# Local attention interleaved with the expert mixture's first product, one Trainium2 chip, 8 cores

## The diff under test

The stages moe, l0attn and ln1 become one stage, mix. Attention now runs by quarters of heads (4 heads, all 2048 tokens), so the q, k and v weights come in four parts, and the normalised input is read four times. After each 16 of its 128 steps, from step 7 on, one chunk of the mixture's first product runs. That product now has 10 weight slots, of which 8 come free at a chunk's end. The attention result goes to DRAM and comes back at the end of the second product. The second product has 8 weight slots and 16 slots of hidden values of its own; its result is stored by halves in its last two rounds. Then one pipeline runs for each block of 128 tokens: output product, residual, gated mixture result, norm, transpose. The sums of absolute values move to layer 1's attention stage, their threshold to the last stage. Buffers are placed by hand, and the scratch of software DMA is set to 4096 bytes.

```diff
@@ -512,343 +523,244 @@
+def stage_mix(K, st):
+    NW = 10
+    POOL, TAIL = K.POOL, K.TAIL
+    wt = [st.at("w1_%d" % n, K.XN + (2 + n) * 8192, 4096) for n in range(NW)]
+    w2 = [st.at("w2_%d" % n, K.XRES + n * 8192, 4096) for n in range(8)]
+    xg = [st.at("xg%d" % s, K.XN + s * 8192, 8 * 512) for s in range(2)]
+    hring = [st.at("hr%d" % r, K.XN + r * 2048, 1024) for r in range(16)]
+    acc = [st.at("acc%d" % u, POOL + u * 4096, 1024, F32) for u in range(NU)]
+    wo = st.at("wo", TAIL, 8192)
+    yg = [st.at("yg%d" % s, POOL + s * 4096, 1024, F32) for s in range(4)]
+    xtok = [st.at("xtok%d" % s, POOL + 16384 + s * 2048, 1024) for s in range(4)]
+
+    xgT = st.at("xgT", POOL, NU * 1024)
...
+    B1 = (3, 0, 1, 2)
+
+    FIRST = [("k", 0, 0), ("q", 0, 0), ("v", 0, 0), ("v", 0, 1), ("k", 0, 1), ("q", 0, 1)]
+    LAST = [("t", NB - 1, 1)]
+
+    def tasks(n):
+        b, x = n // 8, n % 8
+        t = {0: [("v", b + 1, 0)], 2: [("v", b + 1, 1)], 3: [("k", b + 1, 0)], 5: [("q", b + 1, 0)],
+             7: [("k", b + 1, 1), ("q", b + 1, 1)]}.get(x, []) if b + 1 < NB else []
+        if x == 2 and b:
+            t = t + [("t", b - 1, 1)]
+        if x == 6:
+            t = t + [("t", b, 0)]
+        return t
+
+    ORDER = FIRST + [t for n in range(NP) for t in tasks(n)] + LAST
+    BK = {t: 4 + m % 2 for m, t in enumerate(ORDER)}
+    BEFORE = {t: ORDER[m - 2] for m, t in enumerate(ORDER) if m >= 2}
+
+    def owner(t):
+        return se if t[0] in "vt" else ve
+
+    def chunk_at(n):
+        return n // 16 if n % 16 == 7 else None
+
+    def geo(n):
+        b, p, i = n // 8, n % 8 // 4, n % 4
+        qi = 4 * (b % 4) + i
+        return b, p, i, qi, min(3, qi + 1)
+
+    def slot1(m):
+        return (m + 8) % NW
...
     def gp(e):
+        def quarter(q):
+            for n in "kqv":
+                e.dma_start(w[n], K.ins[n + "wl"][q]).then_inc(ald[n].sem, ald[n].mark(q))
+
+        def first(m):
+            n = slot1(m)
+            e.dma_start(wt[n], K.ins["w1l"][m]).then_inc(wld[n].sem, wld[n].mark(m))
+
+        def second(m):
+            n = m % 8
+            e.dma_start(w2[n], K.ins["w2l"][m]).then_inc(vld[n].sem, vld[n].mark(m))
+
+        e.memset(brz, 0.0).then_inc(po.sem, po.mark("z"))
+        quarter(0)
+        for m in range(NW):
+            first(m)
         for c in range(8):
-            for k in range(8):
-                m = 8 * c + k
-                n = m % NW
-                if m >= NW:
-                    e.wait_ge(pe.sem, pe[("h", (m - NW) // 8, NU - 1)])
-                e.dma_start(wt[n], K.ins["w1l"][8 * c + k]).then_inc(
-                    wld[n].sem, wld[n].mark(("1", c, k)))
-        for s in range(16):
+            if c in (1, 3, 5):
+                e.wait_ge(pe.sem, pe[("q", 2 * c + 1, 1)])
+                quarter((c + 1) // 2)
+            e.wait_ge(pe.sem, pe[("h", c, NU - 1)])
+            for m in range(8 * c + 10, min(8 * c + 18, 64)):
+                first(m)
+            for m in range(2 if c == 6 else 0):
+                second(m)
+        for m in range(2, 8):
+            second(m)
+        for s in range(2, 16):
+            e.wait_ge(pe.sem, pe[("y", s - 2, NU - 1)])
             for k in range(4):
-                n = 4 * (s % 2) + k
-                if s >= 2:
-                    e.wait_ge(pe.sem, pe[("y", s - 2, NU - 1)])
-                else:
-                    e.wait_ge(pe.sem, pe[("h", last1(n), NU - 1)])
-                e.dma_start(wt[n], K.ins["w2l"][4 * s + k]).then_inc(
-                    wld[n].sem, wld[n].mark(("2", s, k)))
+                second(4 * s + k)
+        e.wait_ge(pe.sem, pe[("t", NB - 1, 1)])
+        e.wait_ge(ast[0].sem, ast[0][(NB - 1, 0)])
+        e.wait_ge(ast[1].sem, ast[1][(NB - 1, 1)])
+        e.dma_start(wo, K.ins["owl"][:]).then_inc(ald["o"].sem, ald["o"].mark(0))
+        e.wait_ge(yst.sem, yst[(15, NU - 1)])
+        for i in range(NT):
+            s = i % 4
+            if i >= 4:
+                e.wait_ge(ve.sem, ve[("xy", i - 4)])
+            e.indirect_dma_start(
+                out=yg[s], out_offset=None, in_=K.y_sc[:],
+                in_offset=bass.IndirectOffsetOnAxis(ap=K.slot[:, i:i + 1], axis=0)).then_inc(
+                    yld[s].sem, yld[s].mark(i))
...
+        group(0)
+        e.dma_start(edge, K.ins["edge"][:]).then_inc(eld.sem, eld.mark("edge"))
+        group(1)
+        units(0)
+        units(1)
+        e.wait_ge(pe.sem, pe[("q", 0, 1)])
+        group(2)
+        for b in range(NB):
+            if b:
+                keep_attn(b - 1, 1)
+            keep_attn(b, 0)
+            if b + 1 < NB:
+                e.wait_ge(pe.sem, pe[("q", b + 1, 1)])
+                group(b + 3)
+            if b % 2 == 0:
+                keep_hidden(b // 2)
+            if b == 14:
+                for j in range(8):
+                    hidden(0, j)
+        keep_attn(NB - 1, 1)
...
+        for s in (14, 15):
+            for u in range(NU):
+                c0 = (s - 14) * 512
+                e.wait_ge(ve.sem, ve[("acc", s, u)])
+                e.dma_start(K.y_sc[u * 128:(u + 1) * 128, c0:c0 + 512], acc[u][:, c0:c0 + 512]).then_inc(
+                    yst.sem, yst.mark((s, u)))
...
+        def chunk(c):
+            n0 = 16 * c + 7
+            if c == 0:
+                xtr(0)
+            for u in range(NU):
+                ps = K.ps[B1[u % 4]]
                 if c == 0:
-                    e.wait_ge(se.sem, se[("t", g, 7)])
-                    e.wait_ge(wld["o"].sem, wld["o"][0])
-                for j in range(8):
-                    e.matmul(ps, aT[(8 * g + j) % 12][:, i * 128:(i + 1) * 128],
-                             w["o"][:, j * 1024 + half * 512: j * 1024 + half * 512 + 512],
-                             start=(j == 0), stop=False)
-                mm = e.matmul(ps, K.ones_bf[64:97, 0:128],
-                              brow[64:97, half * 512:half * 512 + 512], start=False, stop=True)
-            mm.then_inc(pe.sem, pe.mark(t))
-
-        e.wait_ge(cld.sem, cld[("b", 3)])
+                    e.wait_ge(ve.sem, ve[("xt", u)])
+                    if u + 1 < NU:
+                        xtr(u + 1)
+                if u == 0:
+                    e.wait_ge(ve.sem, ve[("pt", n0 - 1)])
+                elif u == 1:
+                    e.wait_ge(se.sem, se[("ex", 2 * n0 + 3)])
+                elif u >= 4:
+                    e.wait_ge(se.sem, se[("h", c, u - 4)])
+                R.begin(u)
+                for k in range(8):
+                    m = 8 * c + k
+                    s = slot1(m)
+                    if u == 0:
+                        e.wait_ge(wld[s].sem, wld[s][m])
+                    R.matmul(ps, xgT[:, u * 1024 + k * 128: u * 1024 + (k + 1) * 128], wt[s],
+                             start=(k == 0), stop=False)
+                R.end()
+                e.matmul(ps, K.U1[:, u * 128:(u + 1) * 128],
+                         K.b1hl[:, c * 512:(c + 1) * 512], start=False, stop=True).then_inc(
+                             pe.sem, pe.mark(("h", c, u)))
+                if u:
+                    htr(c, u - 1)
+
+        def out_product(i, half):
+            ps = K.ps[(2 * i + half) % 4]
+            if i >= 2:
+                e.wait_ge(ve.sem, ve[("o", i - 2, half)])
+            elif i == 0 and half == 0:
+                e.wait_ge(ve.sem, ve[("acc", 15, NU - 1)])
+                e.wait_ge(ald["o"].sem, ald["o"][0])
+                e.wait_ge(tld.sem, tld[7])
+            for J in range(8):
+                e.matmul(ps, K.xn[:, J * 2048 + i * 128: J * 2048 + (i + 1) * 128],
+                         wo[:, J * 1024 + half * 512: J * 1024 + half * 512 + 512],
+                         start=(J == 0), stop=False)
+            e.matmul(ps, K.ones_bf[64:97, 0:128], K.brow[:, 1024 + half * 512: 1536 + half * 512],
+                     start=False, stop=True).then_inc(pe.sem, pe.mark(("o", i, half)))
...
             for t in tasks(n):
                 task(t)
+            c = chunk_at(n)
+            if c is not None:
+                chunk(c)
             probs(n)
+            if c is not None:
+                htr(c, NU - 1)
             if n:
                 values(n - 1)
...
+        for i in range(NT):
+            for half in range(2):
+                out_product(i, half)
+            if i >= 4:
+                ltr(i - 4)
...
+            xs = K.xres[:, i * 1024:(i + 1) * 1024]
+            if i % 4 == 0:
+                e.wait_ge(xld[i // 4].sem, xld[i // 4][i + 3])
+            for half in range(2):
+                e.wait_ge(pe.sem, pe[("o", i, half)])
+                xh = xs[:, half * 512:(half + 1) * 512]
+                e.tensor_add(xh, xh, K.ps[(2 * i + half) % 4]).then_inc(ve.sem, ve.mark(("o", i, half)))
+            if i and i % 2 == 0:
+                group_scale(i // 2 - 1)
+            e.wait_ge(yld[i % 4].sem, yld[i % 4][i])
+            own(e, ve)
```

(198 more changed lines are left out.)

579 lines of the change are left out of this document (199 added, 380 removed).

## The computation

```python
xn = _layernorm(x)                         # x: 8 x 2048 x 1024
# local attention: 16 heads of 64, window 256 (each query sees 257 keys at most)
Q, K, V = xn @ q_w.T + q_b, xn @ k_w.T + k_b, xn @ v_w.T + v_b
wts = softmax(where(mask, Q @ K.T / 8, -inf))     # per head, banded
attn = (wts @ V) @ o_w.T + o_b
# mixture: each token goes to the expert of its largest logit
idx = argmax(xn @ Wr + br); gate = softmax(xn @ Wr + br)[idx]
h = gelu(xn @ W1[idx] + b1[idx])           # 1024 -> 4096
y = h @ W2[idx] + b2[idx]                  # 4096 -> 1024
x = x + attn + y * gate
xn = _layernorm(x)
x = x + retention(xn) + ternary_ffn(xn)    # weights quantised by mean(abs(W))
```

## The kernel as it stood

| | us |
|---|---|
| time, median of 3 runs (lowest) | 3297.03 (3294.72) |
| the profiled execution: its time | 3292.5 |
| span of its slowest core (all: 3257.3 to 3290.9) | 3290.9 |
| PE busy over the span | 2608.1 (79%) |
| DVE busy | 1528.5 (46%) |
| ACT busy | 888.8 (27%) |
| bytes moved by DMA | 424.94 MB |
| first and last first-product or second-product matmul starts | 182.0 and 1378.3 |

### Its profile

The page is one execution under the profiler, slowest core; times in us unless marked ns, Lnnn a source line. Parts: engine busy times, 40 slices in busy tenths (PEclk is TensorE's granted clock), DMA queues, the critical chain, the costliest instruction groups (busy, mean ns, idle before and its releaser), DMA issues. The chain is left out here.

```text
span 3290.9 us, 51245 instructions; the slowest of 8 cores (3257.3 to 3290.9 us)
## 1 busy us (share of the span) xinstructions
PE 2608.1 (79%) x13578; PEld 1192.4 (36%) x13578; DVE 1528.5 (46%) x2935; ACT 888.8 (27%) x1941; POOL 361.7 (11%) x1024
## 2 busy tenths in 40 slices
PE   7125878888687677558999947888888869999998
PEld 7112333333122232224555523343434423333343
DVE  3301111111254455326666745666666658555543
ACT  2100111222000000016666543334333325401520
POOL 1210010000000000001000002222222220001001
PEclk9997898999698889778999868999999989999999
DMA  6495789892799889895333015021120126345333
GB/s 212 170 171 122 146 159 173 171 185 76 156 178 182 178 156 177 229 240 174 116 115 115 14 27 108 27 64 38 36 66 30 68 81 223 109 148 191 116 112 106
DMA packets 119481, 424.94 MB, mean 129 GB/s; under 512 B 14996, under 2 KB 16660, under 8 KB 99240
## 3 DMA queue, kind: packets, MB, share of 16 engines
q0 software_dynamic: 30016, 188.76, 30.4%
q1 hardware_dynamic: 89208, 232.92, 22.1%
HBM read 513.64 MB, written 67.37 MB: 177 GB/s over the span
## 5 line engine op out<-in xcount | busy, mean ns | idle before, releaser
L499 PE MATMUL psum<-moe_w,moe_xgT 128*128 x2104 | 552.5, 407 | 188.0 <-DMA moe_w<-w1l 106.8
L499 PEld LDWEIGHTS psum<-moe_w,moe_xgT 128*128 128x128 bf16 x2104 | 207.1, 103 | 441.8 <-issue 290.3
L682 DVE COPY moe_hst<-psum 128x512 bf16<-128x512 bf16 x184 | 78.2, 425 | 445.3 <-PE psum L623 443.3
L1642 PE MATMUL psum<-xn_s,l1ffn_wq 128*128 128x512 bf16 x1024 | 235.7, 384 | 14.8 <-DVE l1ffn_wq L1714 14.8
L718 ACT ACTIVATE moe_h<-psum 128x512 bf16<-128x512 f32 x184 | 110.0, 598 | 475.3 <-PE psum L646 469.1
L1673 PE MATMUL psum<-l1ffn_wq,l1ffn_h_g 128*128 128x512 bf16 x1024 | 233.4, 381 | 0.4 <-DVE l1ffn_s1s L1780 0.2
L499 PE MATMUL psum<-moe_w,moe_hst 128*128 x632 | 170.5, 412 | 56.6 <-DMA moe_w<-w2l 44.0
L709 DVE TENSOR_TENSOR moe_w<-moe_w,psum 128x512 f32<-128x512 f32 x196 | 134.8, 688 | 153.7 <-PE psum L499 153.3
L1056 ACT ACTIVATE l0attn_P<-psum,l0attn_nm 128x384 bf16<-128x384 f32 (+2 forms) x256 | 142.0, 559 | 148.7 <-DVE l0attn_nm L965 119.6
L1039 ACT ACT_TABLE_LOAD x1 | 1.3, 1283 | 645.3 <-PE psum L907 645.3
L1714 DVE SCALAR_TENSOR_TENSOR l1ffn_wq<-l1ffn_wf,thr_s,l1ffn_lo 128x1024 bf16<-128x1024 f32 x128 | 164.4, 1285 | 13.3
(11 more groups left out here) (243 smaller groups left out, 3914.6 us busy)
## 6 DMA issues: line engine op xcount, KB each, us to landing
moe_w<-w1l POOLq DMA_DIRECT2D x64, 1024.0 KB, 38.1
moe_w<-w2l POOLq DMA_DIRECT2D x64, 1024.0 KB, 23.2
l1ffn_wf<-wfl SPq DMA_DIRECT2D x64, 512.0 KB, 4.5
l1ffn_wf<-wpl SPq DMA_DIRECT2D x64, 512.0 KB, 3.8
h_sc<-moe_hst SPq DMA_DIRECT2D x40, 512.0 KB, 7.9
xres<-wfl SPq DMA_DIRECT2D x64, 256.0 KB, 3.4
xres<-wpl SPq DMA_DIRECT2D x64, 256.0 KB, 3.0
l1attn_tab<-rot SPq DMA_DIRECT2D x64, 256.0 KB, 2.7
```

The lines of the kernel that those rows point to most:

```text
L499: it = self.e.matmul(out, lhsT, ap, **kw)
L682: e.tensor_copy(hst[j % 3][:, (u % 4) * 512:(u % 4 + 1) * 512], K.psb[4 + n % 2][:, 0:512]).then_inc(ve.sem, ve.mark(("ht", c, u)))
L1642: mm = e.matmul(ps, wq[j % NW][:, c0:c0 + 128], CH(K.xn, kc, g * 1024 + hf * 512, 512), start=(kc == 0), stop=(kc == 7))
```

## Expected

Weight streaming was taken to hold the mixture's products, TensorE attention; sharing one interval, with the second product and output pipeline, starts layer 1 about 230 us earlier, less 20 us for the sums: 3090 us, range 3020 to 3180.

## On the chip

The edit saved 5.0% of the run time.

The kernel now takes 3135.9 us against 3301.0 before, a ratio of 0.950 (95% interval 0.947 to 0.953). The profiled execution took 3132.9 us, its slowest core 3131.3 us against 3290.9 us before.

A forecast was written before the change was run, and what follows sets the result against it.

The forecast's parts named there:

- A chunk without weight waits costs TensorE about 58 us: Mixture's first product: 467 us for seven chunks, less 106.8 of DMA waits and some clock back; eight chunks 465 us.
- Six tiles land within 53 us of attention, with 30 us of waits in all: Between chunks: six weight tiles land in roughly 53 us of attention beside activations and q, k, v weights; 30 us waits.
- First product and attention end at 1135 us: Merged stage: attention about 400 us, eight chunks 465, input transposes 15, changes of work about 40, waits 30; 950 us.
- The second product takes 510 us, to 1645: Mixture's second product: starts with weights and hidden values resident, takes 510 us and ends at 1645.
- The output pipeline takes 75 us and 35 for stores, gathers and the tail, so that layer 1 begins at 1755: After the second product: VectorE and TensorE bound, 4.5 to 5 us a block; layer 1 begins about 230 us earlier.
- The 128 sums of absolute values cost 20 us in layer 1: Layer 1: sums load ScalarE between steps TensorE waits for, giving 20 us back, threshold included.
- The way to a slower kernel, chunks missed by 25 us each and a second product slowed by the smaller DMA scratch: Bursts miss chunks (200 us), second product slows 15% (77 us): about 3365 us; chance of over 2% slower 0.02.

## Afterwards

### Why the prediction was right, and the step that it mis-sized

The kernel went from 3301.0 to 3135.9 us; 3090 was forecast, in a range of 3020 to 3180.

**The main cause is that transfers on which TensorE used to stand now land while it has other work.** Leaving out the first product's weight transfers after those that fill the slots took 72 us off the kernel before (3291 to 3219) and 6 at most off the changed one (3133 to 3127): 66 us or more of the gain. Putting the first chunk ahead of attention again took back 35 us (to 3167.5). The 49 us in which TensorE stood at the start of attention, waiting for its inputs, are gone in the trace, and so are 29 us in which it stood before the second product, waiting for the first hidden values; these two are read from the traces, no run puts them back. Together that is 179 us. Against it stand 14 us more between the second product and layer 1, and 25 in layer 1. That makes some 140 of the 165 us measured; the two traces set side by side put the later chunks' share at 81 us in place of the 66 or more that the runs give, and differ by 160 in all. With all chunks of the first product run together in the changed kernel, the time was 3417 us, and 3150 with the weight transfers left out as well (one execution each): the same transfers that cost 6 us at most interleaved cost 267.

Step by step:

- *A chunk without weight waits costs TensorE about 58 us.* Right in kind, slightly large: 55 us, in the changed kernel and in the kernel before once its later transfers were left out (seven in 383 us, clock 1.00). The way there was partly luck. The forecast took 467 us for seven chunks from a stretch that begins 23 us into the second chunk and holds most of the 29 us stop before the second product, and took off all 106.8 us of weight waits, of which 43 belong to the first chunk. The seven took 464 us: 81 above the 383, of which 64 were waits for weights and 17 went with the granted clock of 0.92.
- *Six tiles land within 53 us of attention, with 30 us of waits in all.* Attention takes 50 to 53 us between two chunks, and no later chunk waited for a tile: TensorE's waits for the first product's weights were 17.4 us, all in the first chunk. The Trainium skill, "DMA: Bandwidth & Descriptors", section "Rules for kernel authors", puts the rule as issuing the transfer early, computing, and waiting late. The trace agrees: DMA was 0.97 busy in 44 us of attention and 0.35 in the chunk before it, in which TensorE was busy for 54.87 of 55 us.
- *First product and attention end at 1135 us.* They ended at 1121, but the terms missed by more and cancelled. The first chunk, forecast at 73 us with its input transposes, took 126, at clock 0.78, with 27 us of waits for its inputs and 17 for weights, and 10 us passed before attention's first product, which no term had. The seven later chunks took 383 us where 406 and 30 of waits were forecast, and attention 420 where 440 was, with the changes of work.
- *The second product takes 510 us, to 1645.* It took 527, to 1648. Weights and hidden values that lay ready at its start saved the 29 us stop ahead of it, which the forecast had booked under the first product. Within it nothing changed: TensorE waited 58.7 us for weights and 60.1 for hidden values, about 53 and 63 before, with the DMA engines 0.94 busy.
- *The output pipeline takes 75 us and 35 for stores, gathers and the tail, so that layer 1 begins at 1755.* This is the mis-sized step. From the last matmul of the second product to the first of layer 1 it took 139 us. That first matmul came at 1787 us; the same matmul came at 1971.5 us before, while the forecast counted from 1985, so what it forecast for that matmul was 1742. The 45 us between 1742 and 1787 are the miss of the whole forecast (3136 against 3090). The pace that the forecast gave was right: from the fifth block on the gathers are 4.5 us apart. The stops beside it were too small, 35 us for the whole: TensorE stood for 15 us for the attention result, 20 us for the gathered mixture result, 7 and 15 us for the last norm and layer 1's weights, 58 in all. The forecast did not add up the bytes of this stretch: 36.9 MB move between 1560 and 1700 us, and the DMA engines are full from 1600 to 1680. That the full engines made the stops long is argued, as no run took bytes out. Letting the gathers wait for 12 stores instead of 46 left the stop at 21 us, as the last of the 12 landed only at about 1677 us. On issuing from several engines the Trainium skill, "DMA: Bandwidth & Descriptors", section "Issuing engines are not separate DMA queues", says that transfers from scalar, sync or gpsimd run on the same 16 engines and interleave. The trace agrees: three engines issue here, the share is 1.00 to 1.04, and a store of 256 KB takes a median of 16.7 us to land, 28.9 us in the run with the earlier gathers.
- *The 128 sums of absolute values cost 20 us in layer 1.* They lengthened its attention from 732 to 756 us, and without them it took 731, with the whole kernel at 3096 us, by its ratio some 29 us below the changed one. The forecast saw ScalarE's work between TensorE's steps, some 13 us; the other 11 are one stop at the start, where a table that VectorE needs stood behind the loads of the sums in SyncE's queue.
- *The way to a slower kernel, chunks missed by 25 us each and a second product slowed by the smaller DMA scratch.* Neither happened: no later chunk waited for a tile, and the second product took 527 us against 534.

### What to carry to other kernels

When one stage is held by transfers and the next by TensorE, and neither needs the other, count the time of both engines over the two together; interleave pieces so that the loads asked for at the end of one piece fit into the time of the next (here 6 tiles in 50 us of attention). The slots then matter less than where they come free: 10 slots were enough interleaved, and ran 284 us slower with the pieces together. Where stores, reloads and the next weights meet at the end of such a stage, add up their bytes before counting on engine times, and look for work moved onto an engine that another waits for in each step, and for loads that stand in an issuing queue ahead of one that is needed sooner. When you read the cost of a repeated piece from a window, put its ends where the piece begins and ends: a window a little late took in a stop of 29 us that had another cause.

### What the runs showed of the hardware

From 1660 to 1680 us, with stores, reloads and loads together, the profiled core moved 407 GB/s, and 372 in the 20 us before. It did so while not all cores asked for as much: in those 20 us four of the eight moved 396 to 409 GB/s, and the other four, further on in the program, 112 to 190. In the windows of weight tiles the core moved 174 to 186 GB/s at a share of 0.94 to 0.97. These figures count the bytes written: a tile counts as 1024 KB and is read as twice that, in f32. So neither the busy share nor the GB/s alone tells what a transfer costs; the kind of transfer has to be looked at.

The granted clock followed TensorE's waits. Over seven chunks of the kernel before it was 0.92, with TensorE busy for 399 of 464 us. With their weight transfers left out it was 1.00, busy for 382 of 383 us, and 0.99 to 1.00 on all eight cores.
